# A mixture stage with an order of steps for each engine, and a top-query search split in two groups

## The diff under test

The one list of the mixture stage becomes two: one for TensorE and one for the other engines, with new places and a period of 20 instead of 30. The steps `less` and `exp` are split by half of the heads, and waits that the single order had made needless are added. The search is done in two groups of 64 (row, head) pairs: group 0 (rows 0 to 3) in the mixture stage, one round behind each of five `ks` and `q` steps; group 1 in the sparse stage, three rounds in the first turn and two in the second. Tiles for the search move into the weights' memory, and the number of a row's first token is computed in the setup. In the sparse stage `r_norm` and the store of row b-2 come behind the first half of the feed-forward of row b-1.

```diff
-PERIOD = 30.0
-PLACES = {
-    ("pick",): 0, ("l1",): 3, ("xs",): 5.5, ("hn",): 6.5, ("hnt",): 7.5, ("k_t",): 9, ("q_t",): 9.5, ("val",): 10,
-    ("s", 0): 13, ("s", 1): 14, ("less",): 17, ("exp",): 19,
-    ("pt", 0): 28.5, ("pt", 1): 29.5, ("o",): 31.5, ("ot",): 35, ("xa",): 36.5, ("hn2",): 40, ("hnt2",): 41,
-    ("gate",): 42.5, ("up",): 44.5, ("ff",): 48, ("x2",): 53, ("xn2",): 59, ("put",): 61,
-    ("load",): 63, ("samp",): 66, ("xst",): 69, ("xt", 0): 70, ("ks",): 71, ("xt", 1): 72, ("q", 0): 74, ("q", 1): 76,
-    ("store_q",): 77, ("qt", 0): 78, ("qt", 1): 80,
-} | {("ms", j): 81 + j for j in range(NT)}
+ROUND_BEHIND = ("ks", "q")
+PERIOD = 20
+PRODUCTS_AT = {
+    ("hnt",): (16, 12.5), ("q_t",): (20, 24), ("k_t",): (21, 20.5), ("s", 0): (24.5, 26), ("val",): (25, 25.5),
+    ("s", 1): (27.5, 27.5), ("pt", 0): (36, 40.5), ("pt", 1): (36.5, 38.5), ("o",): (44.5, 45.5),
+    ("ot",): (47.5, 47), ("xa",): (48.5, 51), ("hnt2",): (58.5, 56.5), ("gate",): (62, 64.5), ("up",): (62, 65),
+    ("ff",): (68.5, 70), ("xst",): (92, 91), ("xt", 0): (93, 92), ("xt", 1): (95, 92.5), ("ks",): (98.5, 96.5),
+    ("q", 0): (98.5, 104.5), ("q", 1): (104.5, 106), ("qt", 0): (105.5, 106.5), ("qt", 1): (108.5, 108),
+    ("ms", 0): (109, 111.5), ("ms", 1): (110, 113.5), ("ms", 2): (110.5, 114), ("ms", 3): (111, 114),
+    ("ms", 4): (111, 115), ("ms", 5): (112, 115), ("ms", 6): (127, 127.5), ("ms", 7): (128, 129.5),
+}
+OTHERS_AT = {
+    ("l1",): 0, ("xs",): 1, ("hn",): 2, ("pick",): 7, ("r1",): 8.5, ("less", 0): 26.5, ("less", 1): 29,
+    ("exp", 0): 29.5, ("exp", 1): 29.5, ("hn2",): 55, ("r2",): 60, ("x2",): 75, ("xn2",): 76.5, ("r3",): 83.5,
+    ("r4",): 86.5, ("put",): 88, ("samp",): 90, ("load",): 113.5, ("store_q",): 122.5,
+}
...
+    products = placed({kind: at for kind, (at, _) in PRODUCTS_AT.items()})
+    others = placed(OTHERS_AT | {kind: at for kind, (_, at) in PRODUCTS_AT.items()})
+    return with_top(products, False), with_top(others, True)
+
+def top_round(nc, w, group, n, numbered):
+    ms, top, idx, num = (w[f"{name}{group}"] for name in ("ms", "top", "idx", "num"))
+    t8 = slice(8 * n, 8 * n + 8)
+    nc.vector.drain()
+    nc.vector.max(top[:, t8], ms[:, :])
+    nc.vector.drain()
+    nc.vector.max_index(idx[:, t8], top[:, t8], ms[:, :])
+    nc.vector.drain()
+    if n < ROUNDS_E - 1:
+        nc.vector.match_replace(ms[:, :], top[:, t8], ms[:, :], -3e38)
+        return
...
+                if kind == "flip":
+                    until_measured(pe, b)
+                    for j in range(NT):
+                        last = nc.tensor.transpose(into[0:GH, j // 4, (j % 4) * P:(j % 4 + 1) * P],
+                                                   w["measure"][:, j, b * GH:(b + 1) * GH], w["ident"][:, :])
...
             order += of(b, "ot", range(KC)) + [("fold", b), ("scatter", b), ("load_ctx", b)]
+            order += of(1, "round", range(3)) if t == 0 else []
+            order += [("rows", 1)] if t == 2 else []
             order += [("gather", b + 1), ("spread_q", b + 1)] if b + 1 < B else []
         else:
             order += of(p, "f2", range(4, NT)) + (of(f, "hn", tiles) if forward else [])
+        if forward:
+            order += mixed(of(f, "ht", range(NHALF), range(KC)) + of(f, "f1", [0], range(F2T)), of(f, "hh", tiles))
+            order += of(1, "round", range(3, ROUNDS_E)) if t == 1 else []
         if late:
             order += of(p, "r_norm", tiles) + [("store", p)]
         if attention:
             order += [("load_x", b)]
         if forward:
-            order += mixed(of(f, "ht", range(NHALF), range(KC)) + of(f, "f1", [0], range(F2T)), of(f, "hh", tiles))
             order += of(f, "f2", range(4))
...
-            top_queries(nc, io, w, ps)
```

More of the change, by code:

```diff
@@ L59 @@
 DEQUANT_ROUNDS = (7, 9, 11, 13)
+GROUPS = 2
+GB = B // GROUPS
+GH = GB * H
 class Memory:
@@ L255, in setup_rest_and_top_tokens @@
         idx_full = m.sem("idx_full")
+        numbered = m.sem("numbered")
+        first_full = m.sem("first_full")
         based = m.sem("based")
@@ L259, in setup_rest_and_top_tokens @@
         sidxf = m.sb("sidxf", [S, 1])
+        first_i = m.sb("first_i", [1, GB, H], I32)
+        first_f = m.sb("first_f", [1, GH])
+        unit = m.sb("unit", [1, 1])
         base = m.sb("base", [P, B], I32)
@@ L334, in _ @@
                 nc.gpsimd.iota(base[:, :], pattern=[[T, B]], base=0, channel_multiplier=0).then_inc(based, 1)
+                nc.gpsimd.iota(first_i[:, :, :], pattern=[[T * H, GB], [1, H]], base=0, channel_multiplier=0)\
+                    .then_inc(numbered, 1)
+                nc.gpsimd.memset(unit[:, :], 1.0).then_inc(numbered, 1)
+                g.wait_ge(numbered, 2)
+                nc.gpsimd.tensor_copy(first_f[:, :], first_i[:, :, :].rearrange("a b h -> a (b h)"))\
+                    .then_inc(numbered, 1)
                 for n, (_, _, dst, _) in enumerate(quant):
@@ L368, in _ @@
                 nc.vector.tensor_scalar(w["centre"][:, :], w["ident"][0:S, 0:S], -1.0 / S, None, ALU.add)
+                v.wait_ge(first_full, 1)
+                for n in range(GROUPS):
+                    nc.vector.tensor_scalar(w["first"][:, n:n + 1], ps[0:GH, 6, 0:1], float(n * GB * T * H), None, ALU.add)
                 v.wait_ge(based, 1)
@@ L382, in _ @@
                                     w["ident"][:, :]).then_inc(sc_full, 1)
+                pe.wait_ge(numbered, 3)
+                nc.tensor.matmul(ps[0:GH, 6, 0:1], first_f[:, :], unit[:, :], start=True, stop=True).then_inc(first_full, 1)
                 pe.wait_ge(loaded, 16 * len(loads))
@@ L414 @@
     "mod_w1": ([P, KC, FT * P], F32), "mod_w2": ([P, KC, FT * P], F32), "mod_w3": ([P, FT, C], F32),
-    "measure": ([P, NT, B * H], F32),
+    "measure": ([P, NT, B * H], F32), "ms0": ([GH, T], F32), "top0": ([GH, 8 * ROUNDS_E], F32),
+    "idx0": ([GH, 8 * ROUNDS_E], U32), "num0": ([GH, 8 * ROUNDS_E], F32),
 }
@@ L421 @@
     "fc1": ([P, KC, F2], F32), "fc1_b": ([P, F2T], F32), "fc2": ([P, F2T, C], F32), "fc2_b": ([P, C], F32),
+    "first": ([GH, GROUPS], F32), "ms1": ([GH, T], F32), "top1": ([GH, 8 * ROUNDS_E], F32),
+    "idx1": ([GH, 8 * ROUNDS_E], U32), "num1": ([GH, 8 * ROUNDS_E], F32),
 }
@@ L1074 @@
 SINGLES = 2
-PAIR_STEPS = ("s", "pt", "gate", "up", "xt", "q", "qt", "ms")
+PAIR_STEPS = ("s", "pt", "gate", "up", "xt", "q", "qt", "ms", "flip")
 SINGLE_STEPS = ("hnt", "k_t", "q_t", "val", "o", "ot", "xa", "hnt2", "ff", "xst", "ks")
-PERIOD = 30.0
-PLACES = {
-    ("pick",): 0, ("l1",): 3, ("xs",): 5.5, ("hn",): 6.5, ("hnt",): 7.5, ("k_t",): 9, ("q_t",): 9.5, ("val",): 10,
[5 rows of a table removed]
-} | {("ms", j): 81 + j for j in range(NT)}
-def mod_order():
-    placed = [(PERIOD * b + at, (kind[0], b, *kind[1:])) for b in range(B) for kind, at in PLACES.items()]
-    return [step for _, step in sorted(placed, key=lambda p: p[0])]
+ROUND_BEHIND = ("ks", "q")
@@ new lines, with placed, with_top @@
+PERIOD = 20
+PRODUCTS_AT = {
+    ("hnt",): (16, 12.5), ("q_t",): (20, 24), ("k_t",): (21, 20.5), ("s", 0): (24.5, 26), ("val",): (25, 25.5),
[6 rows of a table added]
+}
[4 more added lines that the diff above has]
+}
+def mod_order():
+    def placed(places):
+        steps = [(PERIOD * b + at, (kind[0], b, *kind[1:])) for b in range(B) for kind, at in places.items()]
+        return [step for _, step in sorted(steps)]
+    def with_top(steps, rounds):
+        out, since = [], None
+        for n, step in enumerate(steps):
+            out.append(step)
+            measured = sum(s[0] == "ms" and s[1] < GB for s in steps[:n + 1])
+            if measured == GB * NT and since is None:
+                out.append(("flip", 0))
+                since = 0
+            elif since is not None and rounds and step[0] in ROUND_BEHIND and since < ROUNDS_E:
+                out.append(("round", 0, since))
+                since += 1
+        return out + [("flip", 1)]
+    products = placed({kind: at for kind, (at, _) in PRODUCTS_AT.items()})
+    others = placed(OTHERS_AT | {kind: at for kind, (_, at) in PRODUCTS_AT.items()})
+    return with_top(products, False), with_top(others, True)
@@ new lines, in top_round @@
+def top_round(nc, w, group, n, numbered):
[9 more added lines that the diff above has]
+        return
+    nc.vector.tensor_copy(num[:, :], idx[:, :])
+    nc.vector.drain()
+    nc.vector.tensor_scalar(num[:, :], num[:, :], float(H), w["first"][:, group:group + 1], ALU.mult, ALU.add)
+    nc.vector.drain()
+    nc.vector.tensor_copy(idx[:, :], num[:, :]).then_inc(numbered, 1)
@@ L1096, in mod_loop, with top_rows_of @@
+def top_rows_of(io, group):
+    return io["top_rows"][group * GB:(group + 1) * GB].rearrange("b (h u) -> (b h) u", u=S)
 def mod_loop(nc, io, w, ps):
@@ L1112, in mod_loop @@
         }
-        names = """l1_stat l1_step l1_rstd l1_rms hn_ready less_ready exp_done xa_ss rms_step rms_ready hn2_ready
-            l2_stat l2_step l2_rstd l3_stat l3_step l3_rstd chosen ksbd_ready q_stored""".split()
```

(119 more changed lines are left out.)

## What the kernel has to compute

```python
x = x + _layernorm(attn(_layernorm(x)))            # 1: causal attention
x = x + _layernorm(ffn(_layernorm(x)))             # 2: mixture of depths
x = x + _layernorm(sparse(_layernorm(x)))          # 3: ProbSparse attention
x = x + _layernorm(ff_int8(_layernorm(x)))         # 4: dequantized feed-forward

# 2: the 128 best of the 1024 tokens of a batch row go through a block
_, idx = top_k(x @ w_router, 128)
h = rmsnorm(x_sel, g1); q, k, v = h @ W_qkv.T
x_attn = softmax_masked(q k) v @ W_out.T           # 16 heads of 16
h2 = rmsnorm(x_sel + x_attn, g2)
x_proc = x_sel + x_attn + (silu(h2 @ W1.T) * (h2 @ W2.T)) @ W3.T
# 3: queries are measured against 35 sampled keys; the top 35 of each head attend
m = scores_sample.max(-1) - scores_sample.mean(-1)
_, top_idx = top_k(m, 35)                          # for each of 8 x 16 (row, head)
context = mean of v; context[top_idx] = softmax(q_top k) v
```

## Baseline

| | before |
|---|---|
| median time | 3021.38 us |
| the profiled execution's own time | 3020.04 us |
| span in its profile | 3018.3 us |
| PE busy | 2563.3 us (85%) |
| DVE busy | 1633.8 us (54%) |
| ACT busy | 1206.3 us (40%) |
| last reduction of the measure begins | 1997.5 us |
| row numbers of the top queries loaded from | 2023.0 us |

### Its profile

How to read it: one execution, slowest core, us unless ns; L and a number is a source line. 1 busy time by engine, 2 the same in 40 slices (tenths; PEclk the granted TensorE clock), 3 DMA queues, 4 the chain that set the end, 5 groups by cost and what they waited for, 6 DMA issues and landing times. The chain is left out here.

```text
span 3018.3 us, 40610 instructions
## 1 busy us (share of the span) xinstructions
PE 2563.3 (85%) x14316; PEld 1528.3 (51%) x14316; DVE 1633.8 (54%) x4637; ACT 1206.3 (40%) x1994; POOL 910.8 (30%) x1442
## 2 busy tenths in 40 slices
PE   3799999999999999995158888947899999999997
PEld 2244444444545444442137777734566666656664
DVE  2667676767677675772743444342444443443443
ACT  1266666666566666564122232202322322322221
POOL 6040524426160716134012111011324233243142
PEclk9699999999999999998577887968999999999999
DMA  2442250605251524301401111121111021021010
GB/s 96 120 127 72 87 154 35 197 32 170 61 179 51 160 81 141 86 17 56 151 4 54 34 50 52 46 56 48 51 35 44 31 69 43 29 71 43 15 43 28
DMA packets 156117, 220.25 MB, mean 73 GB/s; under 512 B 18591, under 2 KB 122987, under 8 KB 149676
## 3 DMA queue, kind: packets, MB, share of 16 engines
q1 hardware_dynamic: 151820, 213.65, 23.0%
q0 software_dynamic: 4096, 4.01, 0.5%
HBM read 113.75 MB, written 103.88 MB: 72 GB/s over the span
## 5 line engine op out<-in xcount | busy, mean ns | idle before, releaser
L1009 ACT ACTIVATE pt<-ps 128x1024 f32<-128x1024 f32 (+3 forms) x768 | 599.8, 811 | 308.3 <-PE ps L924 210.3
L835 DVE CUSTOM_DVE_ANT_0 masked<-ps,mask_q 128x128 bf16<-128x128 f32 (+3 forms) x1024 | 473.4, 485 | 246.1 <-PE ps L902 243.9
L902 PE MATMUL ps<-sk,sq 96*128 96x512 bf16 (+3 forms) x1536 | 427.7, 337 | 66.5 <-DMA sk<-scratch_stacks 28.9
L921 PE MATMUL ps<-sq,sk 99*128 99x512 bf16 (+3 forms) x1536 | 398.7, 329 | 13.6 <-DMA sq<-scratch_nm_parts 11.5
L839 DVE TENSOR_REDUCE mx<-ps 128x1 f32<-128x512 f32 x512 | 351.7, 687 | 91.0 <-PE ps L902 90.5
L940 PE MATMUL ps<-pt,val 128*32 128x512 f32 (+3 forms) x3072 | 328.1, 499 | 3.5 <-ACT yt L1017 3.5
L902 PEld LDWEIGHTS ps<-sk,sq 96*128 96x128 bf16 x1536 | 132.6, 97 | 385.6 <-issue 104.1
L2086 PE MATMUL ps<-w_fc,eyb 128*128 128x256 f32 x1024 | 229.3, 381 | 14.6 <-ACT eyb L2147 7.8
L921 PEld LDWEIGHTS ps<-sq,sk 99*128 99x128 bf16 x1536 | 147.4, 98 | 161.0 <-ACT pt L1009 59.1
L2074 PE MATMUL ps<-eht,w_fc 128*128 128x512 f32 x512 | 223.2, 594 | 1.5 <-ACT eht L2137 1.4
L2086 PEld LDWEIGHTS ps<-w_fc,eyb 128*128 128x128 f32 x1024 | 191.4, 190 | 49.3 <-ACT eyb L2147 16.1
(11 more groups left out here) (329 smaller groups left out, 4295.6 us busy)
## 6 DMA issues: line engine op xcount, KB each, us to landing
scratch_stacks<-part SPq DMA_DIRECT2D x32, 768.0 KB, 3.7
sq<-scratch_stacks SPq DMA_DIRECT2D x32, 768.0 KB, 8.9
sk<-scratch_stacks SPq DMA_DIRECT2D x32, 768.0 KB, 11.4
scratch_stacks<-part SPq DMA_DIRECT2D x32, 512.0 KB, 4.6
scratch_x<-xr SPq DMA_DIRECT2D x16, 1024.0 KB, 7.7
x<-in_L_attn_x SPq DMA_DIRECT2D x8, 1024.0 KB, 14.4
scratch_stacks<-part SPq DMA_DIRECT2D x32, 256.0 KB, 4.9
xr<-in_L_attn_x SPq DMA_DIRECT2D x8, 1024.0 KB, 6.3
```

Source lines behind the costliest of these rows:

```text
L835: nc.vector.tensor_tensor_reduce(mem["masked"][:, slot, 0:n], ps[:, RING[slot], 0:n], mem["mask_q"][:, BANK - n:BANK], 1.0, -3e38, ALU.add ...
L902: nc.tensor.matmul(ps[:, bank, 0:n], sq[0:ROWS, h, i * P:(i + 1) * P], sk[0:ROWS, h, half * BANK:half * BANK + n], start=True, stop=True)\
L921: last = nc.tensor.matmul(ps[:, bank, 0:n], sk[0:ROWS_M, h, j * P:(j + 1) * P], sq[0:ROWS_M, h, q0:q0 + n], start=True, stop=not diag)
L1009: nc.scalar.activation(pt[:, u % 3, 2 * pair:2 * pair + 2, 0:n], ps[:, bank:bank + 2, 0:n], ACT.Exp, scale=SCALE).then_inc(e["exp_done"], 1)
```

## Forecast, written ahead of the run

TensorE was taken as the mixture stage's limit, though not full. From 3021 us, 21 (search), 45 (mixture stage: 27 and 23 gained, 5 lost) and 2 (final norms) were subtracted, giving 2953 us, between 2918 and 2992.

## Measured

New time over old: 0.9527, so faster.

The changed kernel takes 2877.57 us (2867.26 to 2879.12, 4 runs) against 3018.18 us before: a ratio of 0.9527, with a 95% interval of 0.9500 to 0.9554, or 141 us less. The profiled execution took 2879.12 us, with a span of 2877.4 us.

A forecast was written before the change was run, and what follows sets the result against it.

The forecast's parts named there:

- The idle time of the mixture stage: Mixture stage, 1550 to 1998 us: TensorE's idle time would be 45 us instead of 72, a gain of 27.
- The clock: Mixture stage: TensorE's work at a steadier clock would take about 353 us instead of 376, a gain of 23.
- Five rounds of the search in front of VectorE's other steps: Mixture stage: the first group's five rounds, put in front of other VectorE steps, would cost 5 us.
- The search off the path: Behind the mixture stage: 25 us leave the path, about 4 us of turning and copying replace them; net gain about 21.
- The final norms: Sparse stage, TensorE busy 560 of 600 us at full clock: gain of at most 5 us, 2 put in.
- The other side: Mixture stage: three more periods, each costing an unfilled chain of about 28 us, give about 3039 us; slower had 0.05.

## Review

### Why the prediction was wrong

The direction was right, and the size was not: 68 us less were forecast, 2953 us in all, and 141 us less were measured. Three terms of the sum were too small, above all the idle time that the mixture stage was to lose.

The main cause of the measured outcome is the new order of the steps in the mixture stage, above all TensorE's. With the old places put back and all else of the change kept, the kernel took 2991.4 us, 113.8 us more than with the new ones; with the new places in one order for all engines, it took 2884.8 us, so 106.6 of the 113.8 us stay.

- **The idle time of the mixture stage.** The prediction said that of 72 us some 45 would remain, because filling and draining a deeper overlap would stay. That step failed. From 1550 us to the last reduction, TensorE was idle 7.6 us (330.45 busy of 338 us): a gain of 64 us, not 27. From 1600 to 1800 us it had 40 busy us in each stretch of 40, and from 1840 to 1888 us, with only the last steps of three turns left, it was busy 45.2 of 48 us, so draining cost next to nothing. Filling did remain, though small: of 20.9 us of idle time from 1517 us on, 17.1 lie before 1600 us, where turns are still few.
- **The clock.** The prediction said that the work would shrink from 376 to about 353 us with a steadier clock. The mechanism was right and the size too small: in the same stretch it shrank to 330 us, at a granted clock of 0.95 instead of 0.84. About 6 us of that were only done earlier, before 1550 us; from 1517 us on, the work took 350.1 us instead of 389.5, so the gain is 39 us instead of 23. The term was sized as if a good part of the time at half clock stayed; in one turn of each kernel it went from about 13.8 to 3.4 us. With three steps of the attention alone put back in a row (`o`, which multiplies weights and values, its transpose `ot`, and the output projection `xa`), so that two waits stood behind the short products of `o`, the spell was 6.7 us and the kernel took 2914.1 us, 36.5 us more.
- **Five rounds of the search in front of VectorE's other steps.** They were charged with 5 us. With the old places and the five rounds in the stage, it ended 1.4 us later than without them; TensorE was busy 38.96 of the 40 us in which three of them ran after the change. The charge was too high by most of it, as far as these two figures show.
- **The search off the path.** The forecast of 21 us was right: the time from the last reduction to the loading of the row numbers went from 25.5 to 3.9 us. A round over 64 pairs of row and head takes as long as one over 128 did (MAX8 1220 ns against 1229 ns), so VectorE now spends twice the time on the search, at no cost that shows; three rounds fit in 15.8 us of idle time in the first sparse turn, of which 3.77 us are left.
- **The final norms.** At most 5 us were allowed and 2 put in. Put back alone they cost 7.9 us. The profile before held the hint, and it was not used: VectorE had waited 111.6 us in six places for GpSimd's additions to `ehh`, the output of the feed-forward as it is built up, and TensorE's second products of the feed-forward, at line 2086, had waited for VectorE (6.8 us of matmuls, and 8.8 us of weight loads that overlap them).
- **The other side.** The case against held that three more periods of overlap would each cost an unfilled chain. It didn't come about: the changed kernel spreads a turn that far, and was idle 20.9 us in the whole stage instead of 91.5. More overlap with the old places alone, a period of 20 instead of 30, took 2950.3 us against 2991.4 us: it gained 41.1 us.

Two parts of the change brought the smaller share: separate places for the other engines (the prediction put the greater distance between a product and its inputs down to places for each engine; with one order for all of them the kernel took 2884.8 us, 7 us more, with intervals that overlap), and more overlap by itself, which left 73 of the 114 us to the choice of the places.

### What to carry to other kernels

When an engine works in order and is the limit, ask of each of its steps how much ready work stands between it and the step whose result it needs, and do not take the ends of the pipeline to be unfilled unless the profile shows that nothing is ready there (here 2.8 of the last 48 us were idle, and 17.1 us at the start). Waits behind short products were charged twice on TensorE here: with two of them put back in each turn, TensorE was idle 21.9 us more, 11.9 of them in those waits, and its work took 13.1 us longer. So keep wide, ready products right behind the short ones. A long wait of an engine that isn't the limit is worth following to its end: 111.6 us of VectorE behind GpSimd were 8 us of the kernel.

### What the runs showed of the hardware

TensorE's granted clock fell to half without any idle time ahead of it: in the changed kernel, after the 32 short products of `o`, it was 0.86 over a stretch in which TensorE was busy 12.00 of 12.00 us, and 0.50 from 1670 to 1672 us. It didn't fall behind each `o`: behind the one at 1626 us it stayed at 1.00. In the kernel with one order for all engines, whose order on TensorE is the same, it fell less often, with 0.99 over 1640 to 1800 us against 0.95. What decides between the two isn't shown by these runs. The reverse was seen too: before the change, TensorE stood still for 3.18 us at 1743 to 1746 us, at a granted clock of 1.00. The changed kernel and then the one with one order for all engines, over the 160 us:

```profile
1640.00:1800.00 160.00, 160.00 (x969) 139.52 (x968) 86.14 (x137) 57.86 (x115) 27.44 (x48) 0.95 0.17 54
1640.00:1800.00 160.00, 159.30 (x984) 137.10 (x984) 90.04 (x140) 59.11 (x118) 27.50 (x48) 0.99 0.20 63
```

The Trainium skill, "TensorE: Matmul & The Clock Gate" (section "What's actually happening"), says that "the default state is throttled, and activity releases the throttle"; that ready wide work shortened the spells from 13.8 to 3.4 us agrees with it, while a fall with TensorE busy throughout is one that the idle time of the profile doesn't explain.
